# Wide attention: moving the last weighing and the output rows within a step

### What does this kernel compute?

```python
def _L3_xattn_ref(q, k, v, Wq, Wk, Wv, Wo):
    NUM_HEADS, KEY_DIM, VALUE_DIM, NEG = 16, 64, 64, -1000000000.0
    B, S, _ = q.shape                                   # 8, 256, 256
    query = jnp.einsum('bse,hed->bhsd', q, Wq)
    key_p = jnp.einsum('bse,hed->bhsd', k, Wk)
    value = jnp.einsum('bse,hed->bhsd', v, Wv)
    scores = jnp.einsum('bhqd,bhkd->bhqk', query, key_p) / jnp.sqrt(jnp.asarray(KEY_DIM, jnp.float32))
    causal = jnp.tril(jnp.ones((S, S), dtype=scores.dtype))
    scores = scores + (1.0 - causal) * NEG
    alphas = jax.nn.softmax(scores, axis=-1)
    attention = jnp.einsum('bhqk,bhkd->bhqd', alphas, value)
    attention = attention.reshape(B, S, NUM_HEADS * VALUE_DIM)
    return jnp.einsum('bsf,fe->bse', attention, Wo)

x = x + _L3_xattn_ref(_layernorm(x, axis=-1), ctx_1024, ctx_1024, L3_xattn_Wq, L3_xattn_Wk, L3_xattn_Wv, L3_xattn_Wo)
```

### Which lines change?

Only the list changes. The last weighing ("weigh7") moves from ahead of the first two maxima to behind them; the first half of the output product ("rows") moves from behind the second query features and ahead of maxima 2 and 3 to behind those two. All engines follow the new list. The order among weighings, among maxima and scores, and among features is as it was, so every unit keeps its PSUM bank.

```diff
-WIDE_ORDER = [("weigh6", 2), ("weigh7", 2), ("max0", 1), ("max1", 1), ("q0", 0), ("q1", 0),
-              ("rows", 2), ("max2", 1), ("max3", 1), ("q2", 0), ("y", 2), ("max4", 1), ("max5", 1), ("neg0", 1),
+WIDE_ORDER = [("weigh6", 2), ("max0", 1), ("max1", 1), ("weigh7", 2), ("q0", 0), ("q1", 0),
+              ("max2", 1), ("max3", 1), ("rows", 2), ("q2", 0), ("y", 2), ("max4", 1), ("max5", 1), ("neg0", 1),
               ("kv", 0), ("q3", 0), ("max6", 1), ("max7", 1), ("norm", -1), ("k0", 0),
```

### What does the profiler show before the change?

The page is one execution under the profiler, slowest core; times in us unless marked ns, Lnnn a source line. Parts: engine busy times, 40 slices in busy tenths (PEclk is TensorE's granted clock), DMA queues, the critical chain, the costliest instruction groups (busy, mean ns, idle before and its releaser), DMA issues. The chain is left out here.

```text
span 1720.0 us, 35123 instructions
## 1 busy us (share of the span) xinstructions
PE 1545.9 (90%) x12944; PEld 1202.4 (70%) x12944; DVE 949.9 (55%) x1942; ACT 719.8 (42%) x1585; POOL 556.1 (32%) x905
## 2 busy tenths in 40 slices
PE   7898788998899989999987999999778999999988
PEld 6565566587777656999865666666457777777767
DVE  2676455154765544122266677677634666666664
ACT  1465544331266632211124666677545333333312
POOL 2210015303555503000231146564006444545420
PEclk9798999999999999999988999999889999999989
DMA  5332086544755546999475653554212000000001
GB/s 150 87 80 52 2 294 250 198 154 162 181 139 140 119 140 251 332 347 337 136 192 111 136 126 90 125 123 115 51 60 85 32 32 32 32 32 26 2 2 56
DMA packets 95793, 215.50 MB, mean 125 GB/s; under 512 B 14640, under 2 KB 65201, under 8 KB 86033
## 3 DMA queue, kind: packets, MB, share of 16 engines
q1 hardware_dynamic: 80400, 184.51, 37.1%
q10 hardware_dynamic: 10624, 16.26, 2.6%
q0 software_dynamic: 4608, 12.59, 2.3%
HBM read 147.91 MB, written 65.40 MB: 124 GB/s over the span
## 5 line engine op out<-in xcount | busy, mean ns | idle before, releaser
L1083 DVE TENSOR_REDUCE a_sb_mx<-a_mx 128x4 f32<-128x1024 f32 x192 | 234.8, 1223 | 117.4 <-PE a_mx L902 114.9
L819 ACT ACTIVATE a_sb_probs<-a_ex 128x512 f32<-128x512 f32 x368 | 200.3, 599 | 144.9 <-PE a_ex L925 144.5
L1485 DVE RECIPROCAL a_sb_rden<-a_ot 128x256 f32<-128x256 f32 x64 | 111.1, 1736 | 44.2 <-PE a_ot L1358 44.2
L280 POOL DMA_INDIRECT a_sb_landing<-f_y_slots,g_pos x48 | 47.1, 981 | 264.5 <-POOLq L145 251.1
L925 PE MATMUL a_ex<-a_sb_QP,a_sb_KP 49*128 49x256 f32 x736 | 95.0, 335 | 30.4 <-ACT a_sb_probs L819 18.6
L925 PEld LDWEIGHTS a_ex<-a_sb_QP,a_sb_KP 49*128 49x128 f32 x736 | 58.7, 192 | 81.9 <-issue 50.1
L938 PE MATMUL a_ot<-a_sb_probs,a_sb_v 128*32 128x256 f32 x1536 | 108.9, 403 | 6.7 <-ACT a_sb_probs L819 6.7
L902 PE MATMUL a_mx<-a_sb_KP,a_sb_QP 48*128 48x256 f32 x768 | 89.3, 310 | 24.6 <-DVE a_sb_mx L1083 21.9
L1290 ACT ACTIVATE a_sb_whole<-a_gp 128x512 f32<-128x512 f32 x64 | 38.2, 597 | 168.1 <-PE a_gp L1310 168.1
L902 PEld LDWEIGHTS a_mx<-a_sb_KP,a_sb_QP 48*128 48x128 f32 x768 | 63.3, 199 | 36.8 <-DVE a_sb_mx L1083 26.7
L1470 DVE TENSOR_REDUCE a_sb_mx<-a_sc 128x2 f32<-128x256 f32 (+1 forms) x128 | 62.1, 546 | 41.4 <-PE a_sc L1327 41.2
(11 more groups left out here) (460 smaller groups left out, 3753.9 us busy)
## 6 DMA issues: line engine op xcount, KB each, us to landing
f_sb_wb<-f_w SPq DMA_DIRECT2D x20, 2052.0 KB, 10.7
a_q_moved<-a_sb_qs SPq DMA_DIRECT2D x24, 512.0 KB, 6.2
a_sb_QP<-a_q_moved SPq DMA_DIRECT2D x48, 256.0 KB, 4.4
a_k_moved<-a_sb_ks SPq DMA_DIRECT2D x16, 512.0 KB, 3.1
a_sb_KP<-a_k_moved SPq DMA_DIRECT2D x32, 256.0 KB, 6.0
a_sb_v<-g_values SPq DMA_DIRECT2D x8, 1024.0 KB, 5.4
a_sb_kvT<-ctxT SPq DMA_DIRECT2D x24, 256.0 KB, 3.7
a_sb_QP<-a_q_moved SPq DMA_DIRECT2D x48, 128.0 KB, 4.6
```

The lines of the kernel that those rows point to most:

```text
L819: act.activation(probs[:, group % 3, 2 * (u % 2) + par], ex_of(par, b, u)[:], ACT.Exp, scale=scale)\
L1083: dve.tensor_reduce(pair, MX[:], AX.X, ALU.max, negate=True).then_inc(mx_read, 1)
L1485: dve.reciprocal(rden[:, n], OT[n][:, 1, :])
```

### How long did it take before?

| | before |
|---|---|
| measured time, median of 3 | 1733.51 us |
| the three times | 1733.51, 1735.21, 1722.18 us |
| the profiled execution's own time | 1721.73 us |
| its span | 1720.0 us |
| granted TensorE clock, mean | 0.96 |
| TensorE busy over the span | 1545.9 us (90%) |
| VectorE busy over the span | 949.9 us (55%) |
| ScalarE busy over the span | 719.8 us (42%) |
| GpSimd busy over the span | 556.1 us (32%) |
| TensorE busy, 1342 to 1690 us | 317.44 of 348 us, clock 0.98 |
| VectorE busy, 1342 to 1690 us | 218.89 of 348 us |

### What did the forecast say?

TensorE was taken to set the pace in the wide attention stretch. 6 x 1.5 - 0.8 = 8.2 us, 0.5% of 1733.5, gave 1725 us, range 1712 to 1733, with 0.84 for within 1%.

### Did it help?

Change in run time: -0.71%.

| | before | after |
|---|---|---|
| median, runs side by side | 1727.93 us (18 runs) | 1714.57 us (18 runs) |
| ratio, 95% interval | | 0.9929 [0.9912, 0.9945] |
| span of the profiled execution | 1720.0 us | 1712.2 us |
| TensorE busy over the span | 1545.9 us | 1544.3 us |
| VectorE busy over the span | 949.9 us | 947.6 us |

The kernel became 0.7% faster, about 12 us by the ratio; the interval goes from 9.5 to 15.2 us. The forecast was 8.2 us. The same work is done: the busy times of TensorE and VectorE moved by 1.6 and 2.3 us. What changed is mostly TensorE's waiting: of the 7.8 us by which the span is shorter, 6.2 are idle time and 1.6 busy time.

What follows compares the result with a forecast made beforehand.

Steps and rivals of the forecast that it cites:

- TensorE bounds the stretch: In the wide attention TensorE sets the pace, waiting only in short gaps; the change can only fill those or open others.
- the last weighing's wait: At the batch hand-over, two maxima's products (1.11 us) cover its 0.84 us; query features start about 0.8 us sooner.
- the rows' wait: In six steps the output rows wait 1.27 us for ScalarE; 1.11 us of maxima's products would now come first.
- the last of these steps: Last step with both batches: 1.92 us more on VectorE less 1.11 of products done earlier costs 0.8 us.
- the gain per step: In each of six steps: 0.5 us from earlier rows plus 1.1 of products, less a little hand-over, 1.5 us.
- the hand-over between kinds of products: A little taken off the 0.5 + 1.1 us gain in each of six steps, leaving 1.5 us.
- The strongest way to the other side: VectorE's chain, longer by two maxima, ends after TensorE's features in every step; all seven lose 0.8 us, about 1739 us.

### Why was the prediction right, and where its size was off?

The cause of the gain is TensorE's waiting at the hand-over between batches. Each of the six full steps lost two waits, 0.84 us ahead of the last weighing and 1.27 us ahead of the output rows, and got one of about 0.6 us in return. A step (from one batch's first score product to the next batch's) shrank from 46.86 to 45.10 us, six of them from 281.88 to 271.26: 10.6 us, the same within 0.02 us in a second pair of traces. TensorE's idle time in the six fell from 19.54 to 10.55 us, which is 9.0 of the 10.6, and its busy time from 262.34 to 260.71. The mean granted clock in these steps was 1.00 in all four traces.

- **That TensorE bounds the stretch, and that order alone can help: right.** Its busy time over the whole kernel stayed the same within 2 us while the span fell by 7.8. The waits were for PSUM banks that a division or a copy had yet to free. The Trainium skill says of such gaps ("Perfetto Trace Analysis", Optimization Strategy) that the same bubble repeating on the engine that should be saturated can mean too little SBUF or PSUM. The trace agrees, with 1.27 us for a bank six times over; here the bubbles went by putting other work in them, with the same banks.
- **That the last weighing's wait is covered by two maxima's products: right.** It is gone in all seven steps where two batches meet. The price was seen too: its division stands behind two maxima on VectorE, so it ended 8.44 us after weighing 6 began, and the rows started 0.48 us sooner instead of 0.84. With the weighing alone moved, the rows' wait grew from 1.27 to 1.72 us, a step gained 0.46 us, and the kernel nothing measurable (ratio 1.0024 [0.9997, 1.0052]).
- **That the rows' wait is filled by the next two maxima's products: right, and it is the greater part.** With the rows alone moved, a step gained 1.26 us and the kernel 0.4% (ratio 0.9964 [0.9937, 0.9991]). The two parts make 2.8 + 7.6 = 10.4 us in six steps, the whole change 10.6.
- **That the last of these steps, which has no query features to hide VectorE's chain, loses 0.8 us: right in size.** TensorE's idle time in it went from 5.74 and 5.88 to 6.45 us in both traces of the change, and with the old order put back in that step alone it was 5.66. The rows started 8.51 us after weighing 6 instead of 6.67, 1.84 later, and 1.11 us of products were done earlier, which makes 0.73. In both kernels they followed the end of the last division by 0.1 us.
- **The term that was mis-sized is the gain per step: 1.5 us forecast, 1.77 measured.** The forecast added 0.5 and 1.11 and took off 0.1 for the hand-over between kinds of products. No run shows such a loss. Instead, the rows with the query features behind them and no maxima between reach y in 4.96 us, 0.19 less than the 5.15 of before (6.26 less the 1.11 of the two maxima's products between). The kernel with the rows alone moved shows nearly the same (4.99). So six steps gave 10.6 us and not 9.0, and with 0.7 us lost in the last step the sum is 9.9 and not 8.2. What in TensorE makes the 0.19 us was not tried.
- **The strongest way to the other side did not come about.** It had VectorE's longer chain end behind TensorE's features in every step, as it does in the last, and each of the seven lose 0.8 us. The condition came true and the loss did not: the last division ended 1.67 us behind the features (1442.35 to 1444.02), the next two maxima's products filled 1.11 us of that, and the 0.59 us of waiting that remained is less than the two waits that it replaces.

The measured difference was 12 us in the first comparison, of 18 runs each (0.55 to 0.88%), and, by the ratio, 8.5 in a second one with 12 runs of the change and 17 of before (0.9951 [0.9926, 0.9975], 4 to 13 us); the 9.9 of the corrected sum lies in both intervals. The forecast time was 10 us too high, and the measured 1714.57 is only 2.6 us above the lower end of the range. Of these 10 us, 5.6 come from counting from the median of three runs of before, 1733.51 us, where 18 runs gave 1727.93; 1.7 are the gain's size; the rest lies within the spread of the comparison. So the range held because it had been widened for the spread of the three runs.

Most of the spread between executions goes with the clock. Over 52 executions of the kernel before and 30 of the changed one, a fit of the span by the mean granted clock and the kernel gives 1.3 us for each 0.001 of clock, and at equal clock the changed kernel is 10.4 us shorter (plus or minus 1.0, two standard errors). Fitted the same way with 35 executions of before, the kernel with the last weighing alone moved is 0.2 us shorter (plus or minus 1.6), the one with the rows alone moved 6.7 us (plus or minus 1.6). That fits their steps less what each loses in the last one: 2.8 - 1.6 and 7.6 - 0.9, the losses being idle times against the mean 5.8 of before.

### What carries over to other kernels?

Where every engine walks one list, a unit moved to hide a wait on one engine also moves in the queue of the engine that frees it, so price both: here two maxima (1.92 us) put ahead of a division gave back 0.38 us of a covered wait of 0.84. A wait for a PSUM bank can be filled by work that needs another bank, as the third and fourth maxima's products did. Look at the last steps of a pipeline by themselves, since the work that hides a chain is missing there; and where one change is worth less than the runs' spread, measure steps in the trace at full clock: six of them together repeated to 0.01 and 0.02 us.

### What did the runs show of the hardware that was not expected?

Two traces of the unchanged kernel differed by 1.7 us in one step, the last with both batches: in one the granted clock was 0.98 there, in the other 0.95. In the second, sixteen products of the output rows that take 3.69 us at the full 2.4 GHz (granted clock 1.00) took 5.38 us across a spell of 1.2 GHz: the clock over them was 0.68, and 0.50 in the two us from 1635 to 1637. In the six steps before, where TensorE was idle for 10 to 20 us of 271 to 282, the mean was 1.00; in the last step it stood idle for 5.7 to 7.4 us of 41 to 45, and the mean was 0.92 to 0.98. The Trainium skill ("TensorE: Matmul & The Clock Gate", Part 1, What's actually happening) says that a gate sets this clock by how busy TensorE has been recently. The traces agree in direction, but idle time does not order them: the kernel with the rows alone moved was idle for 6.67 us at 0.92, the full change for 6.45 at 0.96, the weighing alone for 7.36 at 0.94.

The sixteen products of the output rows took 3.62 us up to the next product where a maximum's came behind them, and 3.34 to 3.37 where the query features did; the features then took 1.62 us instead of 1.53. Together that is 0.16 to 0.19 us less, in every kernel that had that order. Why was not tried.
